# Context key and value products moved from single steps of a scan into its bursts of exps

## The chip, the cores and the metric

The kernel runs on eight cores of one Trainium2 chip, two cores for each of four batches. Each core computes the whole 512-step recurrence of its batch and then half of the later rows. The metric is the device time of the slowest core in microseconds (us), less is better.

## The reference, cut to what matters

Four layers follow each other. All of them attend to the same context of 154 rows; the second part of layer 0 is a recurrence over 512 tokens.

```python
# layer 0 (8 heads of 16)
x = x + mha(layernorm(x), layernorm(ctx))
u = (layernorm(x) @ W_in.T + b_in) @ Bmat            # 512 x 64
s = silu(s @ A.T) + u_t                              # for t in 0..511, state of 64
x = x + states @ Cmat + mean(probs) @ W_prog.T + b_prog
# layer 1 (16 heads of 8)
x = layernorm(mha(x, ctx) + x) * gamma + beta
# layer 2: causal self-attention (L2S), attention to ctx (L2X), MLP with gelu
# layer 3 (16 heads of 64): out = mha(layernorm(x), layernorm(ctx)) + x, masked
```

The key and value products of the context (`ctx @ Wk.T`, `ctx @ Wv.T` for layers 1, 2X and 3) depend on inputs alone, so they may stand at nearly any place of the program.

## The kernel before

`make_plan` writes one list of steps by hand, and each engine walks that list in order and issues its own part of every step, with semaphores between engines. So the place of a step in the list is its place in the queue of TensorE (PE), VectorE (DVE), ScalarE (ACT), GpSimd (POOL) and SyncE (SP, which starts the DMAs).

The middle of the program is the scan. A `scan` step t issues on PE the product of the last state (one column, f32), then "warm" matmuls on zeros whose results nobody reads (512 and 128 columns in a plain step, 256 where another item stands in the step), and on ACT one silu that writes the next column. Between two scan steps stands at most one item of other work, taken from `main` (the attention of layers 0, 1 and 2 for earlier chunks) or from `aside_work` (here the context products, each with the number of the step from which it may run). PE, as all engines, works in order, so an item that waits holds the next scan product behind it.

The items that matter here:

- `key_prep(L1)` and `key_prep(L2X)` (step kind `keys`): one f32 product of 160 columns into the PSUM bank G1, read by DVE, and then a `split` of seven DVE operations that cuts the keys into three bf16 parts; SP stores them and loads them again in another order.
- `value_prep` (kind `values`): a product of 128 columns, and one of four 32x32 pieces for the left-over 26 rows, both into bank G0, each copied out by DVE. The second waits for `g0_free` of the first.
- `keys3` (eight of them) and `values3` (three: two of 512 columns, one of four pieces of 256 columns), the keys and values of layer 3. `operand` and `left3` prepare an operand and copy a part of the keys (on POOL).
- `split` of layer 0's queries for chunks 1 to 3 (384 columns), issued just ahead of the scan, with its store and its load (`L_queries<-parts_dram`, 576 KB). The first score product of the scan, `max` of layer 0 at step 25, waits for that load.

At the same time as the first scan steps POOL still fills tiles with constants (`fill`, L798 and L801).

A burst is one scan step in which ACT leaves silu for exps: it loads the exp table, makes the exps of one or more attention units from the score products of PE, and loads the silu table again; the scan stands still. `burst(...)` puts four warm matmuls ahead of the first score product and one between each two (`warm_between`). The bursts stand at steps 70 (layer 0, chunks 1 to 3, nine units), 176 (layer 1, chunk 0, five units), 304 (layer 1, chunk 1), 388 and 463.

## Time and profile before

| | |
|---|---|
| timed runs | 521.78 us median of 3 (520.58 to 523.38) |
| profiled execution, slowest core (core 0) | span 519.7 us |
| other seven cores | 511.1 to 516.4 us |
| PE busy | 456.9 us, 88% |
| DVE / ACT / POOL busy | 38% / 31% / 5% |
| PE on the chain that ended last | 75% |
| scan, core 0 | about 45.8 to 370.1 us |

The time of the profiled execution is the span of its slowest core, from its first to its last instruction; the timed runs are other executions. "Busy" on PE contains the warm matmuls, so 88% says nothing on how much useful work is there. A bracket behind a row of a timeline gives the idle time of the engine ahead of that row and what ended it.

### The profile page before, as it was taken

How to read it: one execution, taken by the hardware profiler on the slowest of the kernel's cores; microseconds unless marked ns; L12 is line 12 of the kernel's file. 1: busy time of each engine (PE TensorE's matmuls, PEld its weight loads, DVE VectorE, ACT ScalarE, POOL GpSimd, SP SyncE). 2: the span in 40 equal slices, each digit the busy share in tenths (PEclk: the TensorE clock that was granted, in tenths of full speed). 3: DMA queues.
4: the chain of work that ended last, by engine and by line, in shares of the span. 5: the costliest groups of instructions: out<-in, count | busy, mean ns of one | idle time of the engine just before them, and what ended most of it. 6: DMA issues, size and time to landing. Idle time of an engine off the chain costs nothing.

```text
span 519.7 us, 9547 instructions; the slowest of 8 cores (511.1 to 519.7 us)
## 1 busy us (share of the span) xinstructions
PE 456.9 (88%) x3765; PEld 256.3 (49%) x3765; DVE 196.3 (38%) x575; ACT 158.9 (31%) x631; POOL 28.2 (5%) x60
## 2 busy tenths in 40 slices
PE   1386799999999999999999999999878878689987
PEld 0143455554545544445545454465445534348776
DVE  2546544022441521241523054403454772532522
ACT  1012123622235322335223623462250024026020
POOL 2108100000000000000000000000000000000000
PEclk9998799999999999999999999999996998989999
DMA  4393410000100020100010020000100100000000
GB/s 111 94 258 120 120 22 0 1 3 1 32 1 1 16 61 1 33 1 1 21 41 1 2 47 16 1 2 1 32 0 2 30 1 1 1 2 1 0 7 6
DMA packets 24388, 14.23 MB, mean 27 GB/s; under 512 B 20786, under 2 KB 23346, under 8 KB 24082
## 3 DMA queue, kind: packets, MB, share of 16 engines
q1 hardware_dynamic: 24056, 12.89, 9.5%
q10 hardware_dynamic: 288, 0.73, 0.5%
q8 instruction: 31, 0.51, 0.4%
q14 instruction: 13, 0.11, 0.1%
HBM read 10.19 MB, written 3.42 MB: 26 GB/s over the span
## 4 chain that ended last, share of the span: by engine, by line
PE 75%; DVE 12%; ACT 5%; issue 4%; DMA 3%; POOL 1%; SPq 0%; DVEq 0%; ACTq 0%; POOLq 0%
PE bank L863 73%; DVE negmax L1457 2%; DMA residual<-in_x 2%; ACT probs L1227 1%; ACT L1248 1%; DVE parts L1276 1%; ACT L1227 1%; PE bank L1098 1%; POOL rstd L847 1%; DMA parts_dram<-parts 1%; PE bank L895 1%; DMA L_queries<-parts_dram 1%; DVE parts L1278 1%; ACT probs_left L1227 1%; DVE projected L1279 1%
## 5 line engine op out<-in xcount | busy, mean ns | idle before, releaser
L863 PE MATMUL bank<-warm_columns,warm_weights 128*128 128x512 bf16 (+2 forms) x997 | 246.5, 313 | 5.4 <-ACT probs L1227 3.2
L863 PEld LDWEIGHTS bank<-states_and_inputs,params 128*65 128x65 f32 x1022 | 101.7, 137 | 125.4 <-ACT states_and_inputs L1248 115.4
L1248 ACT ACTIVATE states_and_inputs<-bank 64x1 f32<-64x1 f32 x511 | 83.9, 164 | 207.6 <-PE bank L863 207.5
L863 PE MATMUL bank<-states_and_inputs,params 128*65 128x1 f32 x1022 | 140.4, 206 | 1.1 <-ACT states_and_inputs L1248 0.9
L863 PEld LDWEIGHTS bank<-warm_columns,warm_weights 128*128 128x128 bf16 x997 | 90.2, 114 | 16.4 <-issue 7.9
L1457 DVE TENSOR_REDUCE negmax<-bank 128x2 f32<-128x320 f32 (+4 forms) x100 | 53.5, 548 | 58.5 <-PE bank L863 58.3
L1227 ACT ACTIVATE probs<-bank 128x512 f32<-128x512 f32 x64 | 37.1, 596 | 27.8 <-PE bank L863 27.3
L847 POOL TENSOR_TENSOR rstd<-rstd 128x1 f32<-128x1 f32 (+2 forms) x19 | 11.3, 592 | 439.3 <-DVE rstd L1321 439.3
L1473 DVE COPY attended<-bank 128x512 f32<-128x512 f32 (+1 forms) x10 | 5.8, 585 | 61.9 <-PE bank L863 61.9
L863 PE MATMUL bank<-L_queries,L_keys 102*128 102x128 bf16 (+4 forms) x224 | 24.2, 253 | 2.9 <-DVE L_queries L1412 1.9
L863 PE MATMUL bank<-L_keys,L_queries 96*128 96x160 bf16 (+2 forms) x96 | 24.9, 333 | 2.1 <-DVE negmax L1457 1.0
L863 PEld LDWEIGHTS bank<-L_queries,L_keys 102*128 102x128 bf16 (+4 forms) x224 | 17.9, 128 | 11.4 <-issue 3.2
L863 PE MATMUL bank<-consts 128*128 128x512 bf16 (+3 forms) x56 | 18.5, 330 | 0.0
L1412 DVE CAST L_queries<-bank 3x512 bf16<-3x512 f32 (+1 forms) x14 | 9.8, 697 | 15.3 <-PE bank L863 15.2
L863 PEld LDWEIGHTS bank<-L_keys,L_queries 96*128 96x128 bf16 (+1 forms) x96 | 11.2, 134 | 8.2 <-DVE negmax L1457 4.9
L1490 DVE RECIPROCAL reciprocals<-bank 128x16 f32<-128x16 f32 (+2 forms) x20 | 4.4, 218 | 26.7 <-PE bank L863 15.1
L1523 DVE TENSOR_TENSOR residual<-bank,residual 128x128 f32<-128x128 f32 (+1 forms) x10 | 3.2, 318 | 27.6 <-PE bank L863 27.6
L863 PE MATMUL bank<-L2S_queries,L2S_keys 102*128 102x128 bf16 x96 | 9.8, 230 | 2.2 <-DVE L2S_queries L1412 1.6
L1473 DVE COPY L_attended<-bank 128x512 f32<-128x512 f32 x2 | 1.4, 692 | 27.1 <-PE bank L863 27.1
L863 PE MATMUL bank<-normedT_own,params 128*128 128x128 f32 x56 | 9.9, 323 | 1.3 <-DVE L_queries L1385 0.7
L863 PE MATMUL bank<-consts,negmax_parts 128*6 128x128 bf16 (+2 forms) x98 | 10.0, 233 | 0.7 <-issue 0.4
L863 PE MATMUL bank<-probs,L_values 128*16 128x128 f32 (+1 forms) x192 | 10.6, 312 | 0.0
(170 smaller groups left out, 421.1 us busy)
## 6 DMA issues: line engine op xcount, KB each, us to landing
params<-in_params SPq DMA_DIRECT2D x1, 2125.0 KB, 16.7
parts_dram<-parts SPq DMA_DIRECT2D x10, 192.0 KB, 2.2
params<-in_params SPq DMA_DIRECT2D x1, 1670.0 KB, 11.1
L2S_keys<-parts_dram SPq DMA_DIRECT2D x8, 96.0 KB
parts_dram<-parts SPq DMA_DIRECT2D x3, 240.0 KB, 3.9
consts<-in_consts SPq DMA_DIRECT2D x1, 672.0 KB, 17.6
parts_dram<-parts SPq DMA_DIRECT2D x1, 576.0 KB, 3.1
L_queries<-parts_dram SPq DMA_DIRECT2D x1, 576.0 KB
```

The source lines that it names most:

```text
L847: nc.gpsimd.tensor_tensor(RS[0:p, 1, at:at + n], RS[0:p, 0, at:at + n], RS[0:p, 2, at:at + n], ALU.pow).then_inc(rstd_ready, 1)
L863: return nc.tensor.matmul(out, lhsT, rhs, start=start, stop=stop, skip_group_check=True)
L895: ins = nc.tensor.transpose(G0[:, b * C:(b + 1) * C], rows, ident())
L1098: ins = nc.tensor.transpose(G0[:, p * 128:(p + 1) * 128], OS[side][:, p * C:(p + 1) * C], ident())
L1227: nc.scalar.activation(out, SBK[st.u % 2][:, 0:w], ACT.Exp).then_inc(p_ready, 1)
L1248: nc.scalar.activation(ZU[0:S, t:t + 1], SCAN[0:S, t:t + 1], ACT.Silu).then_inc(silu_ready, 1)
L1276: return nc.vector.tensor_copy(again[i], src)
L1278: link(nc.vector.tensor_copy(parts[0], x))
L1279: link(nc.vector.tensor_tensor(rest, x, parts[0], ALU.subtract))
L1412: nc.vector.tensor_copy(*negmax_rows(st)).then_inc(g0_free if st.args[-1] else g1_free, 1)
L1457: nc.vector.tensor_reduce(NMX[:, slot, h0:h0 + n_h], MB[i][:, 0:n_h * n].rearrange("p (h n) -> p h n", h=n_h), AXX, ALU.max, negate=True). ...
L1473: nc.vector.tensor_copy(OS[side][:, 0:n], OB[i][:, 0:n]).then_inc(o_free, 1)
```

## The change

The two key products, the four value products and the operand that stood in steps 2, 5, 8, 11, 14, 17 and 20 now stand in the burst of step 70: `values` of layer 1 in place of the first of four warm matmuls, four products in place of `warm_between`, and `values` left of 2X and `operand` behind the last score. `values3` moves from steps 226, 230 and 234 into the bursts of step 176 (part 0 ahead, part 1 behind) and 304 (part 2 ahead), each ahead in place of one warm matmul. The eight `keys3`, which stood at 130, 135, 138, 142 and 206 to 218, now stand at 198, 205, 208, 213, 218, 223, 228 and 233, and `left3` goes from 222 to 238. What else is in the scan keeps its step.

```diff
@@ -437,14 +437,13 @@
     PAUSE = [None] * 16
-    context_work = key_prep(L1, "dve") + value_prep(L1) + [later("operand", L3)] + key_prep(L2X, "dve") + \
-        value_prep(L2X) + [lambda t=t: keys3(t) for t in range(E3 // 128)] + [later("left3")] + \
-        [lambda part=part: values3(part) for part in range(3)]
-
-    def burst(*batches):
-
-        items = [x for layer, b in batches for unit in layer.units(b) for x in [score(layer, b, unit), warm_between]]
-        return ("burst", [warm] * len(BURST_WARM) + items[:-1])
+    context_work = [lambda t=t: keys3(t) for t in range(E3 // 128)] + [later("left3")]
+
+    def burst(*batches, before=(), between=(), after=()):
+
+        scores, beside = [score(layer, b, unit) for layer, b in batches for unit in layer.units(b)], list(between)
+        items = [x for item in scores for x in [item, beside.pop(0) if beside else warm_between]]
+        return ("burst", list(before) + [warm] * (len(BURST_WARM) - len(before)) + items[:-1] + list(after))
@@ -461,12 +460,18 @@
+    keys_1, (values_1, values_1_left), operand_3, keys_2x, (values_2x, values_2x_left) = \
+        key_prep(L1, "dve")[0], value_prep(L1), later("operand", L3), key_prep(L2X, "dve")[0], value_prep(L2X)
     first = PAUSE + [None] * 8 + [x for b in range(1, NB) for x in slow_maxima(L0, b)] + \
-        [burst(*[(L0, b) for b in range(1, NB)])] + \
+        [burst(*[(L0, b) for b in range(1, NB)], before=[values_1],
+               between=[warm_between, values_1_left, warm_between, keys_1, warm_between, values_2x, keys_2x],
+               after=[values_2x_left, operand_3])] + \
         [x for b in range(1, NB) for x in products(L0, b)[:-2]] + [back(L0, 1, rest), None] + state_input(1, rest)
-    chunk = [first] + [second(b) + PAUSE + slow_maxima(L1, b) + [burst((L1, b)) if b < NB - 2 else JOIN] + products(L1, b) +
-                       into_self(b) for b in range(NB - 1)]
+    wide_values = [dict(before=[lambda: values3(0)], after=[lambda: values3(1)]), dict(before=[lambda: values3(2)])]
+
+    chunk = [first] + [second(b) + PAUSE + slow_maxima(L1, b) + [burst((L1, b), **wide_values[b]) if b < NB - 2 else JOIN] +
+                       products(L1, b) + into_self(b) for b in range(NB - 1)]
@@ -474,8 +479,7 @@
-    aside_work = [(2 + 3 * i if i < 7 else 130 + 4 * (i - 7) + (60 if i > 10 else 0), item)
-                  for i, item in enumerate(context_work)]
+    aside_work = [(198 + 5 * i, item) for i, item in enumerate(context_work)]
```

How the queues change is seen in their order. Names lose their layer number where it is a plain digit, so `L_values` may be that of layer 1 or 3. First VectorE at the start of the scan, before: behind the last operation on the queries of layer 0 come the cut of layer 1's keys and the copies of its values.

```order
L1282 TENSOR_TENSOR parts<-projected,parts 128x384
L1276 COPY parts<-parts 128x384
L1288 TENSOR_SCALAR projected<-bank,params 128x160
L1278 CAST parts<-projected 128x160
L1279 TENSOR_TENSOR projected<-projected,parts 128x160
L1276 COPY parts<-parts 128x2x160
L1281 CAST parts<-projected 128x160
L1282 TENSOR_TENSOR parts<-projected,parts 128x160
L1276 COPY parts<-parts 128x160
L1433 COPY L_values<-bank 128x16x8
L1437 COPY L_values_left<-bank 26x4x8 x4
```

The same place on VectorE in the changed kernel (its lines are four higher):

```order
L1286 TENSOR_TENSOR parts<-projected,parts 128x384
L1280 COPY parts<-parts 128x384
L1461 TENSOR_REDUCE negmax<-bank 128x3 x2
L1461 TENSOR_REDUCE negmax<-bank 128x2
L1282 CAST negmax_parts<-negmax 128x8
L1283 TENSOR_TENSOR negmax_rest<-negmax,negmax_parts 128x8
```

Between the queries of layer 0 and the maxima of step 25 VectorE now has nothing to do. Next TensorE in the first half of the burst of step 70, before: one warm matmul between each two score products (`bank<-L_queries,L_keys`).

```order
L863 MATMUL bank<-states_and_inputs,params 65x1
L863 MATMUL bank<-warm_columns,warm_weights 128x512 x4
L863 MATMUL bank<-L_queries,L_keys 32x128 x8
L863 MATMUL bank<-warm_columns,warm_weights 128x512
L863 MATMUL bank<-L_queries,L_keys 128x128 x4
L863 MATMUL bank<-warm_columns,warm_weights 128x512
L863 MATMUL bank<-L_queries,L_keys 128x128 x4
```

The same burst on TensorE in the changed kernel, up to the keys of layer 1 (`bank<-context,params`):

```order
L867 MATMUL bank<-states_and_inputs,params 65x1
L867 MATMUL bank<-params,context 128x128
L867 MATMUL bank<-warm_columns,warm_weights 128x512 x3
L867 MATMUL bank<-L_queries,L_keys 32x128 x8
L867 MATMUL bank<-warm_columns,warm_weights 128x512
L867 MATMUL bank<-L_queries,L_keys 128x128 x4
L867 MATMUL bank<-params,context 32x32 x4
L867 MATMUL bank<-L_queries,L_keys 128x128 x4
L867 MATMUL bank<-warm_columns,warm_weights 128x512
L867 MATMUL bank<-L_queries,L_keys 32x128 x8
L867 MATMUL bank<-context,params 128x160
```

One product now stands where a warm matmul stood ahead of the first score and four where one stood between scores (two of them further on); a sixth is added behind the last score. Last TensorE in the burst of step 176, before, from the state's product to the second score product:

```order
L863 MATMUL bank<-states_and_inputs,params 65x1
L863 MATMUL bank<-warm_columns,warm_weights 128x512 x4
L863 MATMUL bank<-L_queries,L_keys 64x128 x8
L863 MATMUL bank<-warm_columns,warm_weights 128x512
L863 MATMUL bank<-L_queries,L_keys 128x128 x4
```

and in the changed kernel:

```order
L867 MATMUL bank<-states_and_inputs,params 65x1
L867 MATMUL bank<-params,ctx_operand 128x512
L867 MATMUL bank<-warm_columns,warm_weights 128x512 x3
L867 MATMUL bank<-L_queries,L_keys 64x128 x8
L867 MATMUL bank<-warm_columns,warm_weights 128x512
L867 MATMUL bank<-L_queries,L_keys 128x128 x4
```

A product of 512 f32 columns now stands ahead of the first score in place of one warm matmul; a second one stands behind the last score of that burst.

## Rows read from the trace of the kernel before

**Rows 1.** Spans by core: last minus first instruction, mean granted TensorE clock.

```profile
core 0: 519.7 us, clock 0.974
...
core 4: 516.4 us, clock 0.974
core 5: 516.3 us, clock 0.970
```

**Rows 2.** The silus by line, cores 0 and 5: ns min/median/max, first and last start us.

```profile
L1248 ACT ACTIVATE states_and_inputs<-bank x511: 164/164/167, 45.8 to 369.9; 64x1 f32<-64x1 f32 x171
...
L1248 ACT ACTIVATE states_and_inputs<-bank x511: 164/164/166, 44.8 to 365.0; 64x1 f32<-64x1 f32 x171
```

**Rows 3.** Timeline of ACT, core 0: start, us, operation [idle before].

```profile
57.27 0.16 ACT L1248 ACTIVATE states_and_inputs<-bank 64x1 f32<-64x1 f32 x1 [0.51 <-PE bank L863]
...
63.24 0.17 ACT L1248 ACTIVATE states_and_inputs<-bank 64x1 f32<-64x1 f32 x1 [0.37 <-PE bank L863]
```

**Rows 4.** Timeline, core 0, 46 to 56 us.

```profile
46.33 1.21 DVE L1278 CAST parts<-projected 128x384 bf16<-128x384 f32 x1
...
50.76 3.51 POOL L801 MEMSET L2S_keys<- 96x4096 f32 x1
...
51.19 3.18 DVE L1276 COPY parts<-parts 128x320 bf16<-128x320 bf16 x1
...
55.24 0.34 PE L863 MATMUL bank<-params,context 128*32 128x32 f32 x8 [5.43 <-DVE L_values L1433]
...
55.92 0.16 ACT L1248 ACTIVATE states_and_inputs<-bank 64x1 f32<-64x1 f32 x1 [6.05 <-PE bank L863]
```

**Rows 5.** Timeline, the same product of step 8 on core 4, then core 5.

```profile
50.25 0.34 PE L863 MATMUL bank<-params,context 128*32 128x32 f32 x8 [2.27 <-DVE L_values L1433]
...
50.11 0.27 PE L863 MATMUL bank<-params,context 128*32 128x32 f32 x8 [0.25 <-DVE L_values L1433]
```

**Rows 6.** Busy time by window, core 0, then core 5; PEclk is the granted clock.

```profile
56.00:59.50 3.50, 3.50 (x22) 2.23 (x21) 1.32 (x12) 0.91 (x6) 0.00 (x0) 0.50 0.61 161
...
44.80:49.00 4.20, 4.20 (x25) 3.05 (x24) 3.96 (x12) 0.99 (x6) 3.57 (x12) 0.50 0.04 15
```

**Rows 7.** Timeline, first maximum of step 25 on core 0, then core 5.

```profile
65.70 0.66 DVE L1457 TENSOR_REDUCE negmax<-bank 128x3 f32<-128x480 f32 x1 [1.78 <-PE bank L863]
...
59.47 0.66 DVE L1457 TENSOR_REDUCE negmax<-bank 128x3 f32<-128x480 f32 x1 [1.79 <-PE bank L863]
```

**Rows 8.** Timeline of ACT, core 0: silus behind keys3 of step 138, values3 of 226, 234.

```profile
137.23 0.16 ACT L1248 ACTIVATE states_and_inputs<-bank 64x1 f32<-64x1 f32 x1 [1.06 <-PE bank L863]
...
190.53 0.16 ACT L1248 ACTIVATE states_and_inputs<-bank 64x1 f32<-64x1 f32 x1 [0.89 <-PE bank L863]
...
195.68 0.17 ACT L1248 ACTIVATE states_and_inputs<-bank 64x1 f32<-64x1 f32 x1 [0.75 <-PE bank L863]
```

**Rows 9.** Timeline, core 0, the burst of step 176.

```profile
157.03 1.02 PE L863 MATMUL bank<-warm_columns,warm_weights 128*128 128x512 bf16 x4
...
157.39 1.28 ACT L1227 ACT_TABLE_LOAD   x1
...
157.98 0.41 PE L863 MATMUL bank<-L_queries,L_keys 102*64 102x128 bf16 x8
...
158.68 0.60 ACT L1227 ACTIVATE probs_left<-bank 128x512 f32<-128x512 f32 x1
...
159.17 2.27 ACT L1227 ACTIVATE probs<-bank 128x512 f32<-128x512 f32 x4
```

**Rows 10.** Timeline, core 0: a split of 160 columns, and an exp of step 70.

```profile
60.05 0.32 DVE L1287 TENSOR_SCALAR projected<-bank 128x160 f32<-128x160 f32 x1 [2.67 <-PE bank L863]
...
61.72 0.19 DVE L1276 COPY parts<-parts 128x160 bf16<-128x160 bf16 x1
...
93.67 1.08 ACT L1227 ACTIVATE probs<-bank 128x512 f32<-128x512 f32 x2 [0.21 <-PE bank L863]
```

**Rows 11.** Busy time by window, core 7; last columns are DMA share and GB/s.

```profile
57.40:58.40 1.00, 1.00 (x15) 0.56 (x15) 0.22 (x2) 0.33 (x2) 0.00 (x0) 1.00 0.05 10
```

## The prediction

> **What bounds the kernel now.** I read the spans by core first: core 0 ends at 519.7 us, cores 4 and 5 at 516.4 and 516.3 [rows 1]. Then the silus by line: 511 of them from 45.8 to 369.9 on core 0, 44.8 to 365.0 on core 5 [rows 2], so the scan is 62% of the span. The timeline shows its beat. ACT is idle for 0.37 us ahead of a silu of 0.16, so a plain step takes 0.53 us at the full clock; ahead of the silu at 57.27 the idle time is 0.51, so a step takes 0.67 where the granted clock is 0.50, which is 1.2 GHz [rows 3, 6]. That beat is the path from product to silu and back; the warm matmuls lie beside it. What lengthens the scan is what holds PE or ACT beyond the beat. The first reduction of step 25 tells how much of this is in the first steps: 24 plain steps are 12.7 us and the reduction starts 0.34 behind its silu, so it would start at 58.9 on core 0 and 57.9 on core 5. It starts at 65.70 and 59.47 [rows 7]: 6.8 us are lost on core 0 and 1.6 on core 5.
>
> Where they go on core 0 is in the timeline [rows 4]. POOL's fill of 96x4096 begins at 50.76 and takes 3.51 us; the bf16 copy of the key split, 128x320, begins at 51.19 and takes 3.18. PE's next product into G0 (left values of layer 1, step 8) waits 5.43 us for the copy of the values queued behind that split, and the silu behind it comes after 6.05 us of idle time instead of 0.37: 5.68 lost. The same product waits 2.27 us on core 4 and 0.25 on core 5 [rows 5].
>
> **The steps 2 to 20.** All that waited is taken out of them. On core 0 the wait of 5.68 goes, and with it the low clock behind it (0.50 from 56 to 59.5, [rows 6]): six steps at 0.14 is 0.84. The rest of the 6.8, near 0.3, is the two key products. So about 6.7 goes. On core 5 the low clock of 44.8 to 49.0 [rows 6] came ahead of the wait, so I leave it: six steps at 0.14 and a little for the first, 0.95. Of its 1.6 some 0.6 goes. Core 4 waited 2 us more than core 5 on that product, so it gains at least 2.6 less what its clock does.
>
> **values3.** The idle times ahead of the silus behind the two wide products are 0.89 and behind the third 0.75, against 0.37 [rows 8]; I take the second as the first. Gain 0.52 + 0.52 + 0.38 = 1.42.
>
> **keys3.** One of the eight costs something now: the third, at step 138, with 1.06 against 0.37, so 0.69 [rows 8]. It waits for the evacuation of the second, which is queued on DVE behind the split of five steps earlier. In the changed kernel the third stands at step 208, again five steps behind a split (step 203), with the second at 205. The queue is the same but for which copy stands in it. I take 0.5 for it there and 0.1 for the first, at 198, whose evacuation now stands ahead of a layer norm. Net gain 0.1, between -0.6 and 0.7.
>
> **The burst of step 176.** Four warms start at 157.03 and the first score product at 157.98, and it ends at 158.39. The table load of 1.28 us started at 157.39, so ACT can begin the exp at 158.68: there is 0.29 of room [rows 9]. The five exps follow without an idle bracket (0.60, then four in 2.27), so what delays the first delays all. A warm of 512 columns, one a cycle at 2.4 GHz, is 0.21. A wide f32 product holds PE for about 0.85, my estimate: it lengthened a step by 0.52, it replaced 384 warm columns (0.16), and I give the step room of 0.17 beyond them. It replaces a warm, so the first score is 0.64 later and 0.35 to 0.4 of this shows. The second wide product stands behind the last score, where PE only waits for the exps and then ACT loads the silu table for 1.28: hidden; if that cover were gone it would cost 0.85.
>
> The Trainium skill (ScalarE: Activation LUTs, What ACT_TABLE_LOAD costs) adds a drain of 1.38 us to the 1.28 us of a load. By that the room would be 1.7 us and the products ahead free, and the sum 0.6 us lower for the two bursts, 516.4. The exp here starts 0.01 us behind the load, so the row decides.
>
> **The burst of step 304.** The third part lengthened its step by 0.38, so it holds PE 0.14 less than a wide one: 0.71. In place of 0.21 this is 0.5 later, against 0.29 of room: 0.2.
>
> **The burst of step 70.** The product ahead is of 128 f32 columns, by 0.85/4 as long as a warm. Between the scores 160 columns are 0.27, so 0.05 more than the warm, twice. ACT has small gaps here (0.21 ahead of the exp at 93.67, [rows 10]) where a short exp is over ahead of the next score, so these 0.05 show: 0.1 to 0.2. The waits: each product into a bank needs DVE to have emptied it. A split of 160 columns takes DVE from 60.05 to 61.91, 1.9 us [rows 10]. The second keys need only the first operation of the first split; the last left values need the copy queued behind it, and stand behind the last score, with the table load to cover them. I take 0.15, with 0 and 1.5 as bounds. SP's store and three loads of each of the two splits now start in the burst; the next split on SP comes at step 133, over 30 us later.
>
> **Sum.** Costs of the bursts 0.15 + 0.4 + 0.2 = 0.75, gains there 1.42 + 0.1: 0.8 net on every core. Core 0: 519.7 - 6.7 - 0.8 = 512.2. Core 5: 516.3 - 0.6 - 0.8 = 514.9, which is now the slowest. The profiled execution would go from 519.7 to 514.9, by 4.8. The median of the timed runs, 521.8, is 2.1 above that execution; I carry this over: **517.0 us**.
>
> **Rivals.** (1) *The long wait is not what the timed runs hold.* Core 5 gains only 1.4. If the slowest core of most executions is such a core, the time is 521.8 - 1.4 = 520.4. For it: cores 4 and 5 ended within 0.1 us of each other [rows 1], although core 4 waited 2 us more [rows 5], so the early wait alone does not set a core's end. Against: the lowest of three timed runs is 520.58, above all cores but core 0, so they probably hold one as well. Chance 0.13.
>
> (2) *The load of the queries is late next.* The first score product comes at step 25, on core 7 now near 57.5, and the traffic of that load is over by then (10 GB/s from 57.4, [rows 11]), with little to spare. What holds it up is a DVE operation of its split held by POOL as the cast of 1.21 us at 46.33 [rows 4], of which the same form took 0.36 on core 5. Held once more it costs about 0.8, held by the long fill as the copy of 3.18 about 2.6: 517.8 to 519.6. Against: that split was over at 49.97, ahead of the long fill. Chance 0.08. The Trainium skill (SBUF — State Buffer, Who interferes with whom) states that a DVE copy or cast in a two-port mode and a GpSimd operation take a shared pair of ports for a whole instruction. By that rule the wait depends on which began first, so it can move to this split.
>
> (3) *Slower: the clock falls in the bursts.* If the f32 products, some with 32 columns, let the clock fall to 1.2 GHz there, a score and a warm take twice their 0.43, 0.29 more than an exp (four in 2.27, [rows 9]), for 19 units 5.5 us, and some ten steps behind each burst at 0.14 another 4: 517.0 + 9.5 = 526.5. It turns the result to slower from 7.4 us on (4.8 and the 2.6 of the bound below). For it: f32 products replace warms. Against: PE stays as full as before, and steps with such products ran on at the beat of 0.53. Chance 0.04.
>
> **How the numbers follow.** Likeliest case 0.75, own range 515.0 to 518.9 (0.8 of net gain may be -0.9 to 1.4; the 2.1 between profile and median is uncertain by about 1.3, as the three runs spread). With rival 2 and half of rival 1 the range of 8 in 10 is 514.8 to 519.9. About 0.5%, 2.6 us, is what a measurement can tell from no change: faster means below 519.2. Faster: 0.72 of the likeliest and 0.06 of rival 2, 0.78. Same: 0.03, 0.02 and 0.12 of rival 1, 0.17. Slower: rival 3 and 0.01 of rival 1, 0.05.
>
> **What would show each step.** Steps 2 to 24 at 0.53 or 0.67 with no wait, and the first reduction 13.1 us behind the first silu on most cores. Silus behind steps 226, 230, 234 at 0.37 idle. An idle time of about 0.4 ahead of the first exp of step 176 and 0.2 at step 304, none of note at 70. A wait of about 0.5 at step 208. I am wrong if step 25 waits for its queries, if the first burst grows by over 1 us, or if the slowest core is one whose early steps held little.

## The result and the profile after

The changed kernel takes **515.81 us** (median of 4 runs, 514.94 to 516.82) against 521.47 of the kernel before beside it: ratio 0.9877, 95% interval 0.9841 to 0.9914. That is faster by 1.2%; forecast were 517.0 us and the likeliest case. The profiled execution took 515.12 us with a span of 513.0.

Spans by core, after (answers to [rows 1]):

```profile
core 0: 511.8 us, clock 0.980
...
core 5: 512.7 us, clock 0.973
core 6: 513.0 us, clock 0.977
```

Core 6 ends last, and the cores lie within 2.8 us of each other where they lay within 8.6 before. Lines are 4 further down: the silu is L1252, the product L867. The silus of cores 0 and 5 (columns as in [rows 2]):

```profile
L1252 ACT ACTIVATE states_and_inputs<-bank x511: 164/164/165, 45.7 to 362.6; 64x1 f32<-64x1 f32 x171
...
L1252 ACT ACTIVATE states_and_inputs<-bank x511: 164/164/167, 44.2 to 360.5; 64x1 f32<-64x1 f32 x171
```

From these starts the span splits into what lies ahead of the scan, its 510 steps and what lies behind. For a step I take the time from one silu to the next, and call "early excess" what steps 1 to 24 take over 24 times 0.531.

| mean of the 8 cores, us | before | after |
|---|---|---|
| early excess (least, most) | 3.31 (1.57, 6.82) | 0.11 (0.00, 0.58) |
| steps 25 to 510 | 305.11 | 303.85 |
| span | 515.4 | 511.6 |

Over the timed executions the mean span of the eight cores fell by 5.0 us (table of the experiments), over the two profiled ones here by 3.8: the executions differ, so the terms below are read step by step.

**The early steps.** Timeline of core 0, VectorE's last work ahead of step 25, its first reduction, and GpSimd's long fill (answers to [rows 4, 7]):

```profile
46.20 0.80 DVE L1282 CAST parts<-projected 128x384 bf16<-128x384 f32 x1
...
49.17 0.25 DVE L1280 COPY parts<-parts 128x384 bf16<-128x384 bf16 x1
59.32 0.66 DVE L1461 TENSOR_REDUCE negmax<-bank 128x3 f32<-128x480 f32 x1 [9.90 <-PE bank L867]
...
50.21 3.51 POOL L805 MEMSET L2S_keys<- 96x4096 f32 x1
```

The fill still takes 3.51 us, from 50.21, but VectorE has nothing left to be held; the reduction starts 13.7 us behind the first silu (13.1 or 13.2 on the other seven cores), in the profile before 19.9.

**values3 and keys3.** The silu behind step 226, core 0, comes after the plain 0.37 ([rows 8] had 0.89):

```profile
184.14 0.16 ACT L1252 ACTIVATE states_and_inputs<-bank 64x1 f32<-64x1 f32 x1 [0.37 <-PE bank L867]
```

Step 208 waits, as forecast: VectorE's addition for the key product before (0.77 for two, 0.38 each) is still running.

```profile
173.05 0.77 DVE L1292 TENSOR_SCALAR L_keys<-bank,params 64x160 f32<-64x160 f32 x2
...
173.97 0.51 PE L867 MATMUL bank<-ctx_operand,params 128*128 128x160 f32 x2 [0.39 <-DVE L_keys L1292]
...
174.58 0.16 ACT L1252 ACTIVATE states_and_inputs<-bank 64x1 f32<-64x1 f32 x1 [0.93 <-PE bank L867]
```

**The burst of step 176**, core 0 (answers to [rows 9]):

```profile
150.10 1.10 PE L867 MATMUL bank<-params,ctx_operand 128*128 128x512 f32 x2
151.05 0.81 PE L867 MATMUL bank<-warm_columns,warm_weights 128*128 128x512 bf16 x3
151.79 0.41 PE L867 MATMUL bank<-L_queries,L_keys 102*64 102x128 bf16 x8
...
150.46 1.28 ACT L1231 ACT_TABLE_LOAD   x1
152.24 0.60 ACT L1231 ACTIVATE probs_left<-bank 128x512 f32<-128x512 f32 x1 [0.50 <-PE bank L867]
152.79 2.23 ACT L1231 ACTIVATE probs<-bank 128x512 f32<-128x512 f32 x4
```

The value product and three warms stand ahead of the score. The table is loaded at 151.74, the exp starts at 152.24: 0.50 late. In the burst of step 70 two exps wait 0.30 for a score that stands behind a key product of 160 columns (0.21 in [rows 10]):

```profile
87.38 1.08 ACT L1231 ACTIVATE probs<-bank 128x512 f32<-128x512 f32 x2 [0.30 <-PE bank L867]
...
89.14 1.08 ACT L1231 ACTIVATE probs<-bank 128x512 f32<-128x512 f32 x2 [0.30 <-PE bank L867]
```

The windows of the three bursts, core 0 (us, then busy time of PE, PEld, DVE, ACT, POOL, the granted clock, DMA share, GB/s), show the clock at 1.00 in each:

```profile
83.90:91.50 7.60, 7.21 (x87) 4.54 (x86) 5.01 (x23) 6.95 (x12) 0.00 (x0) 1.00 0.13 35
150.30:156.00 5.70, 5.70 (x41) 2.70 (x41) 1.29 (x2) 5.17 (x8) 0.00 (x0) 1.00 0.00 0
225.40:231.20 5.80, 5.16 (x47) 2.55 (x47) 1.68 (x4) 5.52 (x9) 0.00 (x0) 1.00 0.00 0
```

### The profile page after: what moved, and what is told of

Its sections match the earlier page's. It is cut to its first block, busy times and chain, and to the rows that moved or that the text cites. A ratio compares the mean times of both kernels' runs of the same rounds, so it can differ in the third digit from the quotient of the medians.

```text
span 513.0 us, 9544 instructions; the slowest of 8 cores (510.2 to 513.0 us)
## 1 busy us (share of the span) xinstructions
PE 458.1 (89%) x3767; PEld 256.2 (50%) x3767; DVE 192.1 (37%) x575; ACT 158.9 (31%) x631; POOL 28.2 (6%) x60
## 4 chain that ended last, share of the span: by engine, by line
PE 80%; DVE 10%; ACT 4%; issue 3%; DMA 2%; POOL 1%; DVEq 0%; SPq 0%; POOLq 0%; ACTq 0%
PE bank L867 78%; DVE negmax L1461 2%; DMA residual<-in_x 2%; ACT probs L1231 1%; ACT L1252 1%; PE bank L1102 1%; PE bank L899 1%; POOL rstd L851 1%; PE bank L1117 1%; DVE normed L1334 1%; DVE stats L1320 0%; DVE attended L1477 0%; ACT L1231 0%; DVE parts L1280 0%; DVE L_attendedT L1545 0%
## 5 line engine op out<-in xcount | busy, mean ns | idle before, releaser
L867 PE MATMUL bank<-warm_columns,warm_weights 128*128 128x128 bf16 (+2 forms) x999 | 244.7, 311 | 4.5 <-ACT probs L1231 2.2
L867 PEld LDWEIGHTS bank<-states_and_inputs,params 128*65 128x65 f32 x1022 | 100.5, 135 | 127.0 <-ACT states_and_inputs L1252 117.2
L1252 ACT ACTIVATE states_and_inputs<-bank 64x1 f32<-64x1 f32 x511 | 83.9, 164 | 198.8 <-PE bank L867 198.7
L867 PE MATMUL bank<-states_and_inputs,params 128*65 128x1 f32 x1022 | 140.6, 207 | 0.9 <-ACT states_and_inputs L1252 0.6
L867 PEld LDWEIGHTS bank<-warm_columns,warm_weights 128*128 128x128 bf16 x999 | 89.5, 113 | 15.8 <-issue 8.6
L867 PE MATMUL bank<-L_queries,L_keys 102*128 102x128 bf16 (+4 forms) x224 | 24.2, 253 | 2.5 <-DVE L_queries L1416 1.9
L867 PE MATMUL bank<-L_keys,L_queries 96*128 96x160 bf16 (+2 forms) x96 | 24.8, 332 | 1.8 <-DVE negmax L1461 1.0
L867 PEld LDWEIGHTS bank<-L_queries,L_keys 102*128 102x128 bf16 (+4 forms) x224 | 18.0, 128 | 10.3 <-issue 3.0
L867 PE MATMUL bank<-consts 128*128 128x512 bf16 (+3 forms) x56 | 18.5, 330 | 0.0
L867 PEld LDWEIGHTS bank<-L_keys,L_queries 96*128 96x128 bf16 (+1 forms) x96 | 11.2, 134 | 7.6 <-DVE negmax L1461 4.9
L867 PE MATMUL bank<-L2S_queries,L2S_keys 102*128 102x128 bf16 x96 | 9.7, 228 | 2.2 <-DVE L2S_queries L1416 1.6
L867 PE MATMUL bank<-normedT_own,params 128*128 128x128 f32 x56 | 9.9, 323 | 1.0 <-DVE residual L1527 0.5
L867 PE MATMUL bank<-consts,negmax_parts 128*6 128x128 bf16 (+2 forms) x98 | 10.0, 232 | 0.8 <-issue 0.4
L867 PE MATMUL bank<-probs,L_values 128*16 128x128 f32 (+1 forms) x192 | 10.5, 309 | 0.0
```

What stands on the lines that cost most here:

```text
L867: return nc.tensor.matmul(out, lhsT, rhs, start=start, stop=stop, skip_group_check=True)
L1252: nc.scalar.activation(ZU[0:S, t:t + 1], SCAN[0:S, t:t + 1], ACT.Silu).then_inc(silu_ready, 1)
```

## The experiments

Ratios are to the kernel before, run beside them. As the slowest of eight cores is a noisy number, the table also has the mean of all core spans over all timed executions (standard error 0.2 to 0.5); E and L are the means over cores of the early excess and of steps 25 to 510 in the profiled execution. The two series of the changed kernel (4 and 6 runs) stand in one row; E and L are those of the first. Two kernels have one timed run and no interval.

| kernel | time, us | ratio (95%) | mean span | E | L |
|---|---|---|---|---|---|
| before | 521.5 to 521.8 | 1 | 516.2 to 516.6 | 3.31 | 305.11 |
| changed (and after_again) | 515.81 (516.45) | 0.9877 (0.9900) | 511.4 | 0.11 | 303.85 |
| early_only | 517.94 | 0.9927 (0.9909 to 0.9945) | 513.3 | 0.13 | 306.37 |
| late_only | 524.95 | 1.0065 (1.0044 to 1.0086) | 518.6 | 5.02 | 305.77 |
| late_split | 521.61 | 0.9987 (0.9961 to 1.0013) | 515.6 | 6.18 | 303.73 |
| fill_later | 524.27 | 1.0052 (1.0036 to 1.0069) | 519.4 | 2.69 | 309.34 |
| keys3_later | 515.95 | 0.9888 (0.9853 to 0.9924) | 510.5 | 0.15 | 303.39 |
| head_one_warm (1 run) | 516.47 | | 511.2 | 0.02 | 303.42 |
| maxima_17 (1 run) | 523.41 | | 516.7 | 4.35 | 304.87 |
| tuned | 516.28 | 0.9896 (0.9881 to 0.9912) | 511.2 | 0.04 | 305.37 |
| tuned_late | 515.17 | 0.9886 (0.9855 to 0.9917) | 510.8 | 0.11 | 302.72 |
| tuned_later | 515.44 | 0.9881 (0.9846 to 0.9917) | 510.8 | 0.28 | 303.97 |
| tuned_earlier | 516.19 | 0.9895 (0.9863 to 0.9927) | 511.5 | 0.27 | 304.68 |

**early_only: the early half of the change alone.** From the changed kernel:

```diff
-    wide_values = [dict(before=[lambda: values3(0)], after=[lambda: values3(1)]), dict(before=[lambda: values3(2)])]
+    wide_values = [{}, {}]
-    aside_work = [(198 + 5 * i, item) for i, item in enumerate(context_work)]
+    aside_work = [(130 + 4 * i + (60 if i > 3 else 0), item) for i, item in enumerate(context_work)]
```

(values3 is appended to context_work again.)

> Half of the change: the seven products that stood in steps 2 to 20 go into the burst at step 70 as in the changed kernel, while the four key products of the third layer stay from step 130 and its three value products at 226, 230 and 234, as before. Theory (the gain is the stall of steps 2 to 20, and the terms add up): steps 1 to 24 run at the scan's own beat as in the changed kernel (excess under 0.6 us on every core where before had 1.5 to 6.8), step 70 is 0.23 us longer than before, steps 226 to 234 keep their 1.42 us and step 138 its 0.69 us, steps 176, 304 and 208 are as before. That makes the later steps 1.0 us longer than those of the changed kernel: about 516.8 us, 0.990 to 0.991 of before. Rival A (the later half carries a good part of the gain, the early stall was not in the timed executions): 519 to 521 us. Rival B (the later half is worth nothing): 515.8 us, the same as the changed kernel.

Measured: 517.94 us, 3.9 below before. The early excess is 0.00 to 0.16 on seven cores and 0.86 on the eighth, which starts the scan at the low clock; step 70 is 0.23 longer: the theory's mechanism, and neither rival's time. But the time is 1.1 above the 516.8 expected. The steps that the theory named came out as named; step 355, which nobody had touched, took 0.71 more (median), and behind it three cores ran at the low clock for 3.4 to 6.8 us. That step waits for a load of the second layer's queries, which SP issues behind their store, and that behind the load of the keys. SP's issue of the keys' load, core 1 of the changed kernel, then of early_only:

```profile
248.06 1.49 SPq L767 DMA_DIRECT2D L2S_keys<-parts_dram  x2
```

```profile
250.21 2.70 SPq L768 DMA_DIRECT2D L2S_keys<-parts_dram  x2
```

It takes 1.49 us on every core of the changed kernel and 2.19 to 2.70 on six cores of early_only, and all behind it is late. This led to the code fetch, below, which does not explain this case by its step: it runs at steps 339 and 340 in both kernels, and on these six cores it starts 0.56 to 0.84 us behind the start of the issue, in the changed kernel 0.54 to 1.09. What made the issue longer is open.

**late_only: the other half.** The seven products go back to steps 2 to 20; keys3 and values3 stay as changed:

```diff
-    aside_work = [(198 + 5 * i, item) for i, item in enumerate(context_work)]
+    aside_work = [(2 + 3 * i if i < 7 else 198 + 5 * (i - 7), item) for i, item in enumerate(context_work)]
```

> The other half: the seven products stay in steps 2 to 20, the key products of the third layer begin at step 198 and its value products stand in the bursts of steps 176 and 304. Theory: steps 1 to 24 keep an excess of 1.5 to 6.8 us, the largest on cores 0, 4 and 6; steps 226 to 234 and 138 lose 2.1 us, bursts 176 and 304 gain 0.7 and step 208 gains 0.56, so the later steps are 0.8 to 1.0 us shorter than before and the time is 520.5 us, 0.998 of before. Rival A (the early stall is not in the timed executions and the later half carries the gain): 516 to 518 us. Rival B (what the bursts take in cancels what the steps lose): 521.5 us.

Measured: 524.95 us, slower than before, where 520.5 was expected: a miss of the theory and of both rivals. In the profiled execution two things made it. The long early stall, on one core of eight in the profile before, is here on five. Core 3, then core 0, timeline:

```profile
43.99 2.24 POOL L802 MEMSET L_keys<- 128x2560 f32 x1
...
46.34 1.13 DVE L1279 CAST parts<-projected 128x384 bf16<-128x384 f32 x1
...
50.68 3.51 POOL L802 MEMSET L2S_keys<- 96x4096 f32 x1
...
51.11 3.17 DVE L1277 COPY parts<-parts 128x320 bf16<-128x320 bf16 x1
...
55.16 0.34 PE L864 MATMUL bank<-params,context 128*32 128x32 f32 x8 [5.34 <-DVE L_values L1434]
```

```profile
43.59 2.24 POOL L802 MEMSET L_keys<- 128x2560 f32 x1
...
45.74 0.36 DVE L1279 CAST parts<-projected 128x384 bf16<-128x384 f32 x1
...
49.20 0.24 DVE L1277 COPY parts<-parts 128x320 bf16<-128x320 bf16 x1
...
50.42 3.51 POOL L802 MEMSET L2S_keys<- 96x4096 f32 x1
...
50.49 0.27 PE L864 MATMUL bank<-params,context 128*32 128x32 f32 x8 [1.28 <-DVE L_values L1434]
```

On core 3 the fill starts 0.43 ahead of the copy and the copy takes 3.17; on core 0 the copy was over and took 0.24. Which of the two a core gets is settled some 5 us earlier, at the first cast of layer 0's queries. On all 13 cores with the long hold, in the profiles of before, late_only and late_split, this cast starts 0.00 to 0.30 us behind the end of the 2.24 us fill, and takes 0.94 to 1.24; VectorE is then so late that the copy starts 0.43 behind the start of the 3.51 us fill. On eight of the other 11 the cast starts 0.05 to 0.14 ahead of that end and takes 0.36, on three 1.13 ahead and takes 1.34; there the copy starts 1.22 ahead of it. So a tenth of a microsecond at the cast decides over some 4 us of early excess (6.4 to 6.8 and 2.4 on the cores of this profile). What moves the cast by that tenth is open, and with it how many cores of an execution are held.

Second, step 279 waited 0.4 to 1.3 on all eight cores for the load of the queries, and five of them ran at the low clock for 10.2 us behind it. The store ahead of that load is the reason. Its traffic on core 0 in 40 slices from 206.4 to 212 us (busy tenths, then GB/s), the fetch, and the issues of store and load on SP's queue:

```profile
DMA  0199999200000000000000000000000000000110
GB/s 0 44 232 384 254 252 214 53 0 0 0 0 0 0 0 2 7 9 7 11 13 18 18 2 0 0 0 0 0 0 0 0 0 0 0 0 0 42 40 15
...
q8 instruction: 1, 0.02, 1.9%
...
205.71 0.37 SPq L753 DMA_DIRECT2D parts_dram<-parts  x1
210.12 1.51 SPq L762 DMA_DIRECT2D L_queries<-parts_dram  x2
...
214.54 0.30 PE L864 MATMUL bank<-L_keys,L_queries 96*128 96x320 bf16 x1 [1.32 <-DMA L_queries<-parts_dram]
...
216.40:226.60 10.20, 10.20 (x63) 5.65 (x63) 3.67 (x10) 2.62 (x16) 0.00 (x0) 0.50 0.00 0
```

Most of the store is over after 1 us; a last 49 of its 784 packets, a sixteenth, trickle in at 2 to 18 GB/s a microsecond later. The core has 16 DMA engines, so these may be the share of one; the trace does not say which engine took a packet. In between runs one packet of 16384 bytes of kind "instruction", from 206.94 for 1.71 us. Some 20 such packets come within the scan of each kernel, in plain stretches about every 30 steps, at the same step on all cores give or take two. A plain step has 8 instructions of TensorE, its weight loads among them, and adding or leaving out some of these moves the packet (below, 22 more move it from step 267 to 265): I read it as TensorE's code.

**late_split: the fetch moved ahead of the store, nothing else.**

```diff
-        add("scan", t, WARM, after_burst)
+        add("scan", t, (256, 256, 128) if 184 <= t < 200 else WARM, after_burst)
```

> The kernel with the seven products in steps 2 to 20 and the later half of the change, plus one edit: in 11 steps between 184 and 199 the filler of 512 columns is issued as two of 256 (22 more instructions, the same columns). There the fetch ran at step 267, beside the store of the first layer's queries (steps 266 to 268), step 279 waited 0.4 to 1.3 us on every core and five cores ran 10.2 us at the lower clock behind it. Theory: the fetch is expected at step 264, ahead of the store; step 279 takes 0.53 us on every core, no clock falls near it, and the cores that lost 3 us there lose nothing: 522 to 523 us where 525.0 was measured. The stall at step 8 stays (6 us where GpSimd's fill of 3.51 us meets VectorE's copy, 1.6 to 2.5 us where it does not). Rival (the fetch has no part): step 279 waits as before, 525 us.

Core 0, 40 slices from 207 to 213 us, and the two issues:

```profile
GB/s 0 0 55 0 0 0 0 109 0 0 0 0 73 244 266 249 256 164 31 17 10 0 0 0 0 0 0 0 0 0 0 0 0 22 22 5 94 96 111 108
...
207.97 0.36 SPq L753 DMA_DIRECT2D parts_dram<-parts  x1
210.52 1.51 SPq L762 DMA_DIRECT2D L_queries<-parts_dram  x2
```

The fetch now starts 0.6 to 0.7 us ahead of the store's first packet on every core (in late_only 0.2 to 0.7 behind it), the load follows the store's issue by 2.55 us instead of 4.41, step 279 takes 0.53 on seven cores and 0.61 on one, and no clock falls there. L goes from 305.77 to 303.73 and the time from 524.95 to 521.61 (beside them the kernel before took 521.79 and 521.84). The rival is out: 22 instructions of the same columns are worth 2.0 us of later steps. The early stall stayed, on seven cores of the profiled execution. That one has a mean span of 518.6, all ten timed executions 515.6, so most of these probably had the long hold on fewer cores, and the rest of the 3.3 us between the two times is not shown to be the fetch's.

**fill_later: the kernel before with the fill moved.**

```diff
-                    if st.ln in (2, 3):
+                    if st.ln in (2, 3, 4):
-                        for name in FILLS[EARLY:EARLY + 3] if st.ln == 2 else FILLS[EARLY + 3:]:
+                        for name in {2: FILLS[EARLY:EARLY + 3], 3: FILLS[EARLY + 3:-1], 4: FILLS[-1:]}[st.ln]:
```

> The kernel before with one edit that moves no product: GpSimd's last fill, of the keys of the shorter second layer, which stands beside step 4 and runs 3.5 us, is issued a layer-norm later, near step 103. Theory (the fill held VectorE's copy, and the copy held the beat): the copy of step 8's neighbourhood takes well under 1 us, the excess of steps 1 to 24 falls from 6.8 us on core 0 to between 1 and 3 us, and the time to about 517.5 us, with at most one step near 103 longer by up to 3 us. Rival A (VectorE's queue of seven products is too long by itself, with the fill or without): the excess stays at 4 to 7 us on cores 0, 4 and 6 and the time at 521.5 us. Rival B (the low granted clock after the stall, not the stall, takes most of it): copy short, yet the excess falls by 1 to 2 us only, 520 us.

Half right. The copy of 128x320 takes 0.24 on all eight cores and no step 8 is over 3.2. But the time rises to 524.27: the fill fell on another VectorE instruction, near step 111 on every core (core 0, then windows of the same core with the clock in the column after POOL's):

```profile
111.39 3.93 DVE L1330 TENSOR_SCALAR normed<-residual,mean_var,rstd 128x128 f32<-128x128 f32 x3 [1.05 <-POOL rstd L847]
...
111.41 3.51 POOL L801 MEMSET L2S_keys<- 96x4096 f32 x1
...
115.20:118.60 3.40, 3.23 (x14) 2.20 (x15) 0.79 (x2) 0.33 (x2) 0.00 (x0) 0.50 0.00 0
```

Step 111 took 2.4 us more (median), and the low clock came behind. Over the three kernels that keep the products in steps 2 to 20 and the fill beside them, 24 cores in all, the copy took 3.17 or 3.18 on 13, and these have an excess of 6.4 to 6.9. The other 11, and the eight of fill_later, have 1.6 to 4.4: the split's first cast takes 0.36 or 0.44 on those with 1.6 to 2.5 and 0.93 to 1.34 on those with 3.3 to 4.4, held by another fill: that of 2.24 us, where it takes 1.34, and those that follow, where it takes less. Two of these are cores of fill_later whose cast started 0.12 and 0.30 behind the end of the 2.24 us fill, as on the 13, and with the long fill moved their copy took 0.24. One core, with a cast of 0.36 and 10.2 us of low clock, has 3.8. So VectorE's queue alone is worth 1.6 to 2.5, the held casts some 1.7 more, the held copy the rest.

**keys3_later.**

```diff
-    aside_work = [(198 + 5 * i, item) for i, item in enumerate(context_work)]
+    aside_work = [(209 + 4 * i, item) for i, item in enumerate(context_work)]
```

> The changed kernel with one edit: the third layer's key products begin at step 209 and come every fourth step, not at 198 every fifth, so that none of them stands at step 208. Theory (step 208 waits because the product's addition stands behind the rest of VectorE's queue at that step): step 208 is back at 0.53 us, 0.56 us less, no new wait at 209 to 221: 515.25 us. Rival (the wait moves to the step that takes its place): one of steps 209, 213, 217 or 221 is longer by 0.3 to 0.6 us: 515.8 us, as the changed kernel.

Step 208 is back at 0.53 on every core and no step took its place; L falls by 0.46 and the mean span by 0.9 (standard error 0.4). The time, 515.95, can't tell this from the changed kernel.

**head_one_warm.**

```diff
-        return ("burst", list(before) + [warm] * (len(BURST_WARM) - len(before)) + items[:-1] + list(after))
+        return ("burst", list(before) + [warm] * (1 if before and len(batches) == 1 else len(BURST_WARM) - len(before)) + items[:-1] + list(after))
```

> The changed kernel with one edit: behind the third layer's value product at the head of the bursts of steps 176 and 304 stands one filler of 512 columns, not three (two fewer, 0.81 us for three in the changed kernel). Theory (in the changed kernel the product at the head, 1.10 us, pushes the first score past the end of ScalarE's table load, and the burst is longer by what is pushed): the first score moves 0.54 us ahead, step 176 is back from 6.05 to 5.56 us and step 304 from 5.76 to 5.56, so the later steps are 0.7 us shorter. Rival (the burst is longer because products and exps share the banks, or because of the product behind the last score): step 176 stays over 5.9 us and step 304 over 5.7. A granted clock of 0.50 in either burst would say that the fillers were needed.

```profile
149.69 1.28 ACT L1231 ACT_TABLE_LOAD   x1
151.04 0.60 ACT L1231 ACTIVATE probs_left<-bank 128x512 f32<-128x512 f32 x1
151.58 2.23 ACT L1231 ACTIVATE probs<-bank 128x512 f32<-128x512 f32 x4
```

Core 0: the exp starts 0.07 behind the load, step 176 takes 5.61 instead of 6.05, step 304 5.56 instead of 5.76. What was pushed was the first score, and the products behind the last score cost nothing that shows. The rival is out.

**maxima_17: how near the queries' load is.**

```diff
-    first = PAUSE + [None] * 8 + [x for b in range(1, NB) for x in slow_maxima(L0, b)] + \
+    first = PAUSE + [x for b in range(1, NB) for x in slow_maxima(L0, b)] + \
```

> The changed kernel with the eight empty steps ahead of the first maxima left out, so that the first score product of the scan stands at step 17, not 25. In the changed kernel the last packet of the queries' load lands 0.9 to 2.2 us ahead of step 25 and 2.1 to 3.3 us behind the start of step 17. Theory (the load is the next to be late, with a margin of 0.9 to 2.2 us at step 25): TensorE waits 2.5 to 4 us at step 17 for the load, on every core, the low clock follows it on several, and the time is 3 to 6 us longer than the changed kernel's: 519 to 522 us. Rival (the load is not what step 25 needs last, or lands much earlier): no wait over 0.5 us at step 17, 515.8 us.

Core 0, timeline and window:

```profile
56.44 0.56 PE L867 MATMUL bank<-L_keys,L_queries 96*128 96x160 bf16 x3 [3.33 <-issue]
...
54.30:64.50 10.20, 8.06 (x52) 5.30 (x53) 3.00 (x8) 1.80 (x11) 0.00 (x0) 0.50 0.13 37
```

Step 17 takes 3.0 us more (median), the clock falls to 0.50 for 6.8 to 20.5 us on every core, 523.41 us. The row names no releaser; that it is the load is seen by the last packet, which lands 1.1 to 1.6 us ahead of the silu behind the wait on all eight cores.

**The versions meant to beat both.** In "tuned" the second layer's products stand between the scores at 176 and 304, values3 behind the last scores at 304, 388 and 463, keys3 from step 209 (the main lines of the edit):

```diff
-    wide_values = [dict(before=[lambda: values3(0)], after=[lambda: values3(1)]), dict(before=[lambda: values3(2)])]
+    wide_values = [dict(between=[warm_between, values_2x, warm_between, values_2x_left]),
+                   dict(between=[warm_between, keys_2x], after=[lambda: values3(0)])]
-    tile = PAUSE + slow_maxima(L2S, 0) + [burst((L2S, 0))] + products(L2S, 0) + front(L2X, 0, 1, "dve") + \
+    tile = PAUSE + slow_maxima(L2S, 0) + [burst((L2S, 0), after=[lambda: values3(1)])] + products(L2S, 0) + front(L2X, 0, 1, "dve") + \
```

> A version meant to beat both: in the burst at step 70 only the value product of the first layer stands ahead of the scores; the second layer's value products stand between the scores at 176, its key product at 304; the third layer's value products stand behind the last score of the bursts at 304, 388 and 463; its key products begin at step 209, behind step 208's own work. Theory (a product costs nothing where the burst's exps still wait for ScalarE, and costs its time where it stands ahead of a score; step 208's wait is VectorE's queue at that step): against the changed kernel step 176 is 0.4 to 0.5 us shorter, 304 0.2, 208 0.56, step 70 0.1 to 0.2: 1.3 to 1.5 us in all, 514.4 us, 0.997 of the changed kernel. Rival A (the products behind the last score lengthen each burst by what they take, 1.1 us on three bursts): no better than the changed kernel, 516 to 517 us. Rival B (the key products meet another wait at 209 to 221): 515.0 us.

Its steps came as expected: steps 70, 176, 208 and 304 take what they took before the change (7.46, 5.56, 0.53, 5.56). Yet L is 305.37, for step 355 waits 1.7 to 2.4 on every core and the clock falls on seven. The fetch had moved from step 339 to 343, into the store of the second layer's queries. The three versions below move only the fetch, by the widths of the fillers in steps up to 331.

> Theory: in the kernel of the run before (values and keys products behind or between the scores) step 355 waits 1.7 to 2.4 us on every core, and seven of eight cores then run 3.4 to 6.8 us at the lower clock, because a code fetch of 16384 bytes (queue 8, kind instruction) runs at step 343, while the second layer's queries are being stored: the packets of one DMA engine come up to 2 us behind the others, and the load behind the store starts late. Here the filler matmul of 128 columns is left out in 15 steps between 303 and 331, which takes 30 instructions out of TensorE's stream ahead of that place: the same fetch is expected near step 347, after the store and before the load, the wait of step 355 under 0.5 us, steps 356 to 361 at the beat, and the time 3 us shorter: 513.3 us. Rival A (the fetch is a bystander; the store is slow because eight cores store at once, or because of the place of the products): the wait stays at 1.7 to 2.4 us, 516.3 us. Rival B (the fetch only moves its damage on, to the load behind): the wait is 0.5 to 1.5 us, 514.5 to 515.5 us. Fewer filler columns could also lower the granted clock in steps 303 to 331: those steps would show 0.63 to 0.67 us in place of 0.53.

> The same store, approached from the other side: in 24 steps between 290 and 331 the filler of 512 columns is issued as two of 256, the same columns in 48 more instructions. Theory: the fetch that hit the store at step 343 is expected at step 337 to 338, behind the store of the keys (steps 335 to 337) and ahead of their load (from 340); step 355 waits 0.1 to 0.5 us and the time is 513.5 us. Rival A (the fetch is a bystander): the wait stays at 1.7 to 2.4 us, 516.3 us. Rival B (more filler instructions cost by themselves): the 24 steps are longer than 0.531 us, up to 0.05 us each, 514.7 us.

> The version with the products between and behind the scores and the filler of 128 columns left out in 27 steps between 284 and 331 (54 instructions, before 30 in 15 steps), so that the code fetch that ran at steps 344 to 346, inside the store of the second layer's queries, runs at 347 to 349, behind it. Theory: step 355 waits 0 to 0.3 us where 0.34 to 0.95 was measured, the later steps take 302.1 us against 303.8 of the changed kernel, and the time is 1.5 us under the changed kernel's, run beside it here: 514.4 us. Rival A (the fetch now meets the load): 0.5 to 1.5 us at step 355, 515.3 us. Rival B (what the scan gains is lost in the 150 us behind it, where spans differ by 4 us from core to core): no difference to the changed kernel that can be measured.

```diff
-        add("scan", t, WARM, after_burst)
+        add("scan", t, (512,) if 303 <= t < 332 else WARM, after_burst)
```

(tuned_later: from 284; tuned_earlier: (256, 256, 128) from 290.) Core 0 of tuned, then of tuned_late: the store of the second layer's queries with its time to landing, and TensorE's wait for their load in step 355 (1.45 and 0.4; the step is 1.70 and 0.67 longer than 0.53).

```profile
parts_dram<-parts SPq DMA_DIRECT2D x1, 192.0 KB, 4.6
...
256.86 0.38 PE L867 MATMUL bank<-L2S_keys,L2S_queries 96*128 96x512 bf16 x1 [1.45 <-DMA L2S_queries<-parts_dram]
```

```profile
parts_dram<-parts SPq DMA_DIRECT2D x1, 192.0 KB, 3.6
...
PE bank L867 <- DMA L2S_queries<-parts_dram: 0.4, 1, 0.4
```

| fetch runs at step | it meets | step 355 beyond 0.53, 8 cores |
|---|---|---|
| 338 to 340 (before, changed, after_again) | start of the keys' load | 0.10 to 1.01 |
| 339, 340 (early_only) | the keys' load | 0.76 to 1.94 |
| 336 (tuned_earlier, 5 cores) | store of the keys | 1.66 to 2.69 |
| 339 (tuned_earlier, 3 cores) | start of the keys' load | 0.42 to 1.61 |
| 343, 344 (tuned) | start of the queries' store | 1.68 to 2.42 |
| 344 to 346 (tuned_late) | its end | 0.34 to 0.95 |
| 347, 348 (tuned_later) | the gap behind it | 0.67 to 1.01 |

tuned_late did half of what the theory said: the fetch ran at 344 to 346 for 347, the wait was 0.34 to 0.95 for "under 0.5", and the time 515.17 for 513.3, nearer to rival B. tuned_earlier was aimed at step 337 and hit the store of the keys on five cores; its filler steps did not grow. This is the cleanest comparison of all, as both cases are in one execution of one kernel: on those five cores the store of the keys lands after 3.62 to 4.28 us, on the other three after 2.20 or 2.21. On two of these three, SP's issue of the keys' load took 2.46 and 2.57 us as in early_only, and step 355 waited 1.36 and 1.61. In tuned_later the fetch was clear of both transfers (on one core it began 0.03 us ahead of the store's end) and the wait did not fall further: rival A's number, without its reason. What holds the last 0.7 to 1.0 is open. Where in the store the fetch falls is not all either: it begins 1.9 us behind the issue on core 7 of tuned and on core 4 of tuned_late, and the store lands after 5.16 and 3.29. In tuned_later the clock also fell among the steps with the narrower filler, from 284 on, on two cores, on core 4 for 10.2 us with no wait ahead of it, on core 7, behind a wait of 0.35 at step 279, for the whole of this window; in the other kernels it fell there for 10.2 us only behind waits of 0.68 or more.

```profile
213.30:230.40 17.10, 17.10 (x95) 9.11 (x95) 4.68 (x12) 5.77 (x23) 0.00 (x0) 0.50 0.00 1
```

tuned_late has the shortest later steps, 302.72, 1.1 below the changed kernel, and a mean span 0.6 below. Its time, 515.17, against 515.81 and 516.45 of the changed kernel, is not told apart by the intervals: rival B of tuned_later. I can't call it faster.

> The changed kernel itself, once more, on the same chip as the version of the run before this one: 515.8 us, 0.988 of before. Its steps 1 to 24 have an excess under 0.6 us on every core, and its later steps take 303.8 us (median of the cores) if the difference of 1.0 us to before belongs to the program and not to one execution.

Measured: 516.45 us (ratio 0.9900, 0.9874 to 0.9927), E 0.06 and 0.29 at most, L 304.05 (303.84 as the median over cores of each step), so these belong to the program.

## Why the prediction was right, and where it missed

- **Steps 2 to 20.** The cause held: the work on VectorE, held by GpSimd's fill. Core 0 lost 6.82 and loses 0.58, a gain of 6.2 for 6.7, because it now has its own low clock to 48.3 us. Core 5 gained 1.57 where 0.6 was given: I left it the low clock of 44.8 to 49.0, and after it is not there (granted 1.00 in that window). Such a clock at the start of the scan comes and goes with the execution: of the other profiles after_again has none on core 5, tuned_later one to 50.2 us. Of two runs of the same copy, one with a 3.51 us fill just begun took 3.17 us, one without 0.24 (late_only). The Trainium skill (SBUF — State Buffer, Who interferes with whom) has a GpSimd operation and a VectorE copy or cast in a two-port mode lock a shared port pair for a whole instruction; the two durations agree with it.
- **values3.** Three steps fell by 0.52, 0.52 and 0.38: 1.42, as computed.
- **keys3.** Step 138 gave 0.69, step 208 cost 0.56 (0.5), step 198 nothing (0.1), and step 133 gave 0.10 that I had not seen: 0.23 for 0.1.
- **The bursts.** Step 176 cost 0.49 (0.35 to 0.4), 304 0.20 (0.2), 70 0.23 (0.15): 0.92 for 0.75. With the value product ahead the first score of step 176 starts 1.33 behind the start of the table load, in [rows 9] 0.59: pushed by 0.74, where I had 0.64: the wide product is worth 0.95, not 0.85. The Trainium skill (ScalarE: Activation LUTs, What ACT_TABLE_LOAD costs) adds a drain of 1.38 us to each switch of tables, and by that the push would have been hidden. The trace disagrees: the load of 1.28 starts 0.02 behind the silu, and with one warm the exp starts 0.07 behind the load.
- **Later steps in all.** Forecast -0.8, measured -1.0 as the median over cores of each step; 0.16 of it is step 279, where the fetch met the store before (a store of 3.6 us on core 0, after 2.1). I had not counted code as traffic.
- **The slowest core.** This is the step that missed: core 5 was to end last at 514.9 and ended at 512.7. Beyond the 0.6 and 0.8 it gained 0.64 ahead of the scan, 0.97 in steps 1 to 8, 0.63 in steps 405 to 409, where the low clock of 298 us had been, 0.62 at step 355 and 0.23 at 279; behind the scan it lost 0.88. I took the clock and waits of one execution for properties of the core. The slowest is now core 6 at 513.0, 1.9 below the forecast span. The 2.1 added to it was misread too. It is not what lies between a profiled execution and a median, but between the time of one execution and the span of its slowest core: 515.12 and 513.0 here, and 1.97 to 2.61, 2.05 on the mean, in 94 timed executions. By that the profiled execution before is the timed run of 521.78, and not another one; it happened to be the median of its three, and the profiled one after lies 0.7 below its median. So the miss of the time is 1.9 less 0.7, 1.2 us, and that it is no larger is partly luck.
- **The rivals.** (1) The long wait not in the timed runs: out, early_only alone is 3.9 below before. (2) The queries late at step 25: did not come, the last packet lands 0.9 to 2.2 us ahead (after_again: 0.8 to 2.2); maxima_17 shows what it costs when it does. (3) The clock in the bursts: 1.00 in all three.

The long hold of the copy came on 1 core of 8 in the profile before and on 12 of 16 in late_only and late_split, whose engines have the same work up to there. What differs is on which side of the end of a fill the first cast starts (late_only, above); why it starts there is open. So the gain of the early steps is not one number: what a core has to gain there was 1.6 to 6.8 us in the profile before, and the mean of the cores gained 3.2.

## What to carry to other kernels

Work laid beside a serial chain is free only while no queue it uses can be held; look for the engine that holds it (a fill on GpSimd), and put the work where another wait, here ScalarE's table load and exps, covers it, behind the first score rather than ahead of it. A store or load that was quick in one kernel can be slow in the next for no change of its own, if the number of instructions ahead of it shifts a code fetch into it. Gains of 1 us are read from the steps, not from the slowest of eight cores.

## What the runs showed of the hardware

- **Code fetches collide with transfers.** One packet of 16384 bytes takes 0.9 to 2.1 us. The store of the first layer's queries (192 KB) lands after 3.1 to 4.4 us where the fetch starts between 0.4 us ahead of its first packet and 0.7 behind (before, late_only), after 2.5 to 3.0 where it starts 0.6 to 0.7 ahead (late_split), and after 2.1 to 2.2 where it starts 0.8 to 1.0 behind (changed). The store of the second layer's queries takes 4.6 to 5.2 in tuned and 3.2 to 4.1 in the changed kernel, that of the keys 3.6 to 4.3 and 2.2 on the two groups of cores of tuned_earlier. The Trainium skill (Runtime: NRT & Kernel Launch, Instruction fetch mechanics) has code refilled in blocks of 16 KiB by a queue of its own, at a cost "mostly hidden". The block size agrees with the packets here; the cost does not where a chain waits for the store, 2.0 us on the mean core in late_only.
- **A wait can be paid twice.** Behind waits of 0.68 to 1.28 at step 279 on five cores of late_only the granted clock is 0.50 for 10.2 us, behind those of step 17 in maxima_17 for 6.8 to 20.5, and a step takes 0.63 to 0.68 instead of 0.53. Behind 0.44 to 0.51 on the other three cores of late_only it stayed at 1.00; behind 0.48 on one core of early_only it fell for 3.4.
- **The part behind the scan sets the slowest core.** Over 112 cores of the profiled executions it takes 146.0 to 153.2 us, and a straight line through 144.8 us, plus 0.31 for each us that its records show at the low clock, has a correlation of 0.98. Which core has how much of it changes with each execution.
